# Keys projected first, stacking in halves between score units, late values in the selection

### What does this kernel compute?

```python
qkv = (x @ qkv_w + qkv_b).reshape(B, N, 3, H, dk)          # N 375, H 8, dk 16
q, k, v = (jnp.moveaxis(qkv, (2, 3), (0, 2))[i] for i in range(3))
scores = jnp.einsum('bhnd,bhmd->bhnm', q, k) * scale
M = jnp.max(scores, axis=-1) - jnp.mean(scores, axis=-1)
n_top = max(1, min(int(N * 0.25), N - 1))                  # 93
_, top_idx = jax.lax.top_k(M, n_top)
...                                                        # rows outside top_idx get a uniform softmax
out = jnp.einsum('bhnm,bhmd->bhnd', attn, v)
```

### What was edited?

Keys are projected ahead of queries, into bank 7, and queries into bank 6. The sum of x over its rows is accumulated into the last column of xT itself, so that the key projection's own last column gives the sum of keys; the separate matmul for it, and the two memsets of that column, are gone. A stacking step (8 matmuls) is now two steps of 4, keys and queries, each waiting for its own remainder. The value projection of batches 2 and 3 waits for a stack of batch 3 and stands in the selection; batch 3's goes to bank 4. The weights arrive as keys and queries in one transfer, values and query bias in the next. The orders are rewritten: among other things no score unit of batch 3 stands before `choose(0)` any more.

```diff
-P_ID, P_W, P_BQ, P_END = 0, 128, 128 + 3 * C, 129 + 3 * C
+P_ID, P_W, P_V, P_BQ, P_END = 0, 128, 128 + 2 * C, 128 + 3 * C, 129 + 3 * C
...
     "PE":
-    "... s2 s2 s2 a3 a2 s2 s2 s2 s2 a3 s2 a3 s2 s2 s2 a3 c0 c0 s3 c0 c0 c0 c0 c0 c0 c0 a3 c0 a3 s3 c0 c0 f0 f0 c0 ..."
+    "... s2 s2 a3 s2 s2 a3 s2 s2 a3 s2 s2 s2 a3 c0 a3 a3 a3 c0 c0 c0 c0 c0 c0 c0 c0 a2 c0 s3 a3 c0 c0 f0 f0 c0 ..."
     "DVE":
-    "... s2 s2 a3 k1 s2 a3 k0 s2 s2 s3 k0 c0 c0 c0 ..."
+    "... s2 s2 a3 s2 a3 k1 s2 k0 s2 s2 k0 c0 c0 c0 ..."
...
             sp.dma_start(early[:, 0:P_W], a["early"][:, 0:P_W]).then_inc(s_id, 16)
-            sp.dma_start(early[:, P_W:], a["early"][:, P_W:]).then_inc(s_w0, 16)
+            sp.dma_start(early[:, P_W:P_V], a["early"][:, P_W:P_V]).then_inc(s_w0, 16)
+            sp.dma_start(early[:, P_V:], a["early"][:, P_V:]).then_inc(s_wv, 16)
             sp.dma_start(sel_f[:], a["stacking"]).then_inc(s_stk, 16)
...
-                    pe.wait_ge(A["v"], b)
+                    pe.wait_ge(A["stack"], HP * b)
                 pe.wait_ge(A["xT"], b + 1)
-                mm(ps[:, 5, 0:NE], wqkv[:, 0:C], xT[u][:], start=True, stop=True).then_inc(A["q_proj"], 1)
-                mm(ps[:, 4, KSUM:KSUM + 1], wqkv[:, C:2 * C], xsum[:, b:b + 1], start=True, stop=True).then_inc(A["k_mean"], 1)
-                yield
-                if b:
-                    pe.wait_ge(A["stack"], HP * b)
-                mm(ps[:, 6, 0:NE], wqkv[:, C:2 * C], xT[u][:], start=True, stop=True).then_inc(A["k_proj"], 1)
+                mm(ps[:, 7, 0:NE], wqkv[:, C:2 * C], xT[u][:], start=True, stop=True).then_inc(A["k_proj"], 1)
+                yield
+                mm(ps[:, 6, 0:NE], wqkv[:, 0:C], xT[u][:], start=True, stop=True).then_inc(A["q_proj"], 1)
                 yield
                 if b == 0:
                     pe.wait_ge(s_sel, 1)
+                else:
+                    pe.wait_ge(A["v"], min(b, LATE_V))
                 for p0 in (0, 2):
-                    pe.wait_ge(A["q_lo"], b + 1)
-                    pe.wait_ge(A["k_lo"], b + 1)
                     if p0:
                         pe.wait_ge(A["stack"], HP * b + 2)
-                    for k, n in enumerate("qk"):
+                    for k, n in ((1, "k"), (0, "q")):
+                        pe.wait_ge(A[n + "_lo"], b + 1)
                         for part in range(2):
                             for p in (p0, p0 + 1):
...
-                    yield
-                pe.wait_ge(A["stack"], HP * b + 3)
+                        yield
+                pe.wait_ge(A["stack"], HP * (b if b < LATE_V else B - 1) + 3)
+                if b == 0:
+                    pe.wait_ge(s_wv, 16)
                 for t in range(NT):
-                    last = mm(ps[0:TP, 5, C * t:C * t + C], xT[u][:, TP * t:TP * t + TP], wqkv[:, 2 * C:3 * C], start=True, stop=True)
+                    last = mm(ps[0:TP, value_bank(b), C * t:C * t + C], xT[u][:, TP * t:TP * t + TP], wqkv[:, 2 * C:3 * C], start=True, stop=True)
...
-                fn(xT[u][:, 0:N], ps[:, 4, 0:N], ACT.Identity, accum_out=xsum[:, b:b + 1]).then_inc(A["xT"], 1)
+                fn(xT[u][:, 0:N], ps[:, 4, 0:N], ACT.Identity, accum_out=xT[u][:, N:N + 1]).then_inc(A["xT"], 1)
...
+                act.wait_ge(A["k_proj"], b + 1)
+                fn(kneg[:, b:b + 1], ps[:, 7, N:N + 1], ACT.Copy, scale=-1.0 / N).then_inc(A["kneg"], 1)
+                act.wait_ge(A["kneg"], b + 1)
+                fn(parts["k"][0][:], ps[:, 7, 0:NE], ACT.Identity, bias=kneg[:, b:b + 1]).then_inc(A["k_hi"], 1)
...
-                for n, bank, bias in (("q", 5, bqT), ("k", 6, kneg[:, b:b + 1])):
+                for n, bank, bias in (("k", 7, kneg[:, b:b + 1]), ("q", 6, bqT)):
```

More of the change, by code:

```diff
@@ L58 @@
 WARM = 4
-KSUM = 400
+LATE_V = 2
 WARM_ROUNDS = 4
-P_ID, P_W, P_BQ, P_END = 0, 128, 128 + 3 * C, 129 + 3 * C
+P_ID, P_W, P_V, P_BQ, P_END = 0, 128, 128 + 2 * C, 128 + 3 * C, 129 + 3 * C
 ATTENTION = "B0 B1 T0 T1 T2 T3 V0 T4 T5 V1 T6 T7 V2 E0 T8 D0 T9 V3 T10 T11 V4 V5 E1 D1 U0 O0 N0 N1".split()
@@ L217, in audio_tower @@
         xT = [sb(f"xT{u}", [128, NE]) for u in range(2)]
-        xsum = sb("xsum", [128, B])
         kneg = sb("kneg", [128, B])
@@ L307, in audio_tower @@
         s_lam_done = sem("s_lambda_scales")
-        s_end = sem("s_zero_columns")
+        s_wv = sem("s_value_weights_and_query_bias")
         s_one = sem("s_ones_of_shifts")
@@ L311, in audio_tower @@
         A = {n: sem("A_" + n) for n in
-             "x_turned xT k_mean kneg q_proj k_proj v_proj q_hi k_hi v q_lo k_lo pair stack scores maxed".split()}
+             "x_turned xT kneg q_proj k_proj v_proj q_hi k_hi v q_lo k_lo pair stack scores maxed".split()}
         T = {n: sem("T_" + n) for n in "turned rows chain mask".split()}
@@ L356, in readers_of_scores, with value_bank @@
             return max(0, n - 1 if n < UNITS * CHOICES[0][1] else n)
+        def value_bank(b):
+            return 4 if b == B - 1 else 5
         def choice_bank(g):
@@ L443, in project @@
                 if b == 0:
-                    pe.wait_ge(s_end, 2)
                     pe.wait_ge(s_w0, 16)
                 else:
-                    pe.wait_ge(A["v"], b)
+                    pe.wait_ge(A["stack"], HP * b)
                 pe.wait_ge(A["xT"], b + 1)
-                mm(ps[:, 5, 0:NE], wqkv[:, 0:C], xT[u][:], start=True, stop=True).then_inc(A["q_proj"], 1)
-                mm(ps[:, 4, KSUM:KSUM + 1], wqkv[:, C:2 * C], xsum[:, b:b + 1], start=True, stop=True).then_inc(A["k_mean"], 1)
+                mm(ps[:, 7, 0:NE], wqkv[:, C:2 * C], xT[u][:], start=True, stop=True).then_inc(A["k_proj"], 1)
                 yield
-                if b:
-                    pe.wait_ge(A["stack"], HP * b)
-                mm(ps[:, 6, 0:NE], wqkv[:, C:2 * C], xT[u][:], start=True, stop=True).then_inc(A["k_proj"], 1)
+                mm(ps[:, 6, 0:NE], wqkv[:, 0:C], xT[u][:], start=True, stop=True).then_inc(A["q_proj"], 1)
                 yield
@@ L468, in project @@
                                           start=(part == 0), stop=(part == 1))
-                                if k and part:
+                                if n == "q" and part:
                                     last.then_inc(A["pair"], 1)
-                    yield
-                pe.wait_ge(A["stack"], HP * b + 3)
+                        yield
+                pe.wait_ge(A["stack"], HP * (b if b < LATE_V else B - 1) + 3)
+                if b == 0:
+                    pe.wait_ge(s_wv, 16)
                 for t in range(NT):
-                    last = mm(ps[0:TP, 5, C * t:C * t + C], xT[u][:, TP * t:TP * t + TP], wqkv[:, 2 * C:3 * C], start=True, stop=True)
+                    last = mm(ps[0:TP, value_bank(b), C * t:C * t + C], xT[u][:, TP * t:TP * t + TP], wqkv[:, 2 * C:3 * C], start=True, stop=True)
                 last.then_inc(A["v_proj"], 1)
@@ L758, in project @@
                     act.wait_ge(A["pair"], HP * b)
+                act.wait_ge(A["k_proj"], b + 1)
[3 more added lines that the diff above has]
+                yield
                 if b == 0:
-                    act.wait_ge(s_w0, 16)
+                    act.wait_ge(s_wv, 16)
                 act.wait_ge(A["q_proj"], b + 1)
-                fn(parts["q"][0][:], ps[:, 5, 0:NE], ACT.Identity, bias=bqT).then_inc(A["q_hi"], 1)
-                yield
[L764 to L768, removed]
+                fn(parts["q"][0][:], ps[:, 6, 0:NE], ACT.Identity, bias=bqT).then_inc(A["q_hi"], 1)
                 yield
@@ L780, in project @@
                 act.wait_ge(A["v_proj"], b + 1)
-                fn(v4[b][0:TP, :, :, 1:1 + DK], ps[0:TP, 5, 0:NT * C].rearrange("p (t h d) -> p t h d", t=NT, h=H), ACT.Copy).then_inc(A["v"], 1)
+                fn(v4[b][0:TP, :, :, 1:1 + DK], ps[0:TP, value_bank(b), 0:NT * C].rearrange("p (t h d) -> p t h d", t=NT, h=H), ACT.Copy).then_inc(A["v"], 1)
                 yield
@@ L917, in _ @@
             g_.memset(mhalf[:], -0.5).then_inc(s_set, 1)
-            for u in range(2):
-                g_.memset(xT[u][:, N:NE], 0.0).then_inc(s_end, 1)
             for b in range(B):
@@ L983, in remainders @@
                 if b == 0:
-                    dve.wait_ge(s_w0, 16)
-                for n, bank, bias in (("q", 5, bqT), ("k", 6, kneg[:, b:b + 1])):
+                    dve.wait_ge(s_wv, 16)
+                for n, bank, bias in (("k", 7, kneg[:, b:b + 1]), ("q", 6, bqT)):
                     dve.wait_ge(A[n + "_hi"], b + 1)
```

### What did one profiled run look like?

The page is one execution under the profiler, slowest core; times in us unless marked ns, Lnnn a source line. Parts: engine busy times, 40 slices in busy tenths (PEclk is TensorE's granted clock), DMA queues, the critical chain, the costliest instruction groups (busy, mean ns, idle before and its releaser), DMA issues.

```text
span 296.3 us, 4161 instructions; the slowest of 8 cores (294.1 to 296.3 us)
## 1 busy us (share of the span) xinstructions
PE 262.5 (89%) x1434; PEld 182.5 (62%) x1434; DVE 172.6 (58%) x507; ACT 154.9 (52%) x337; POOL 27.9 (9%) x53
## 2 busy tenths in 40 slices
PE   6698898881599997899999899999999999999992
PEld 3454544541344533543554359879979989998991
DVE  0467767569986789788473645483737622541221
ACT  2333324232048585588588566856456556545550
POOL 7050100100000010211020210120100000000000
PEclk9755555555589799999999999999999999999998
DMA  4657900000000000000000004000310040004000
GB/s 105 137 147 276 270 26 1 0 1 2 0 0 0 2 0 0 2 1 0 2 0 0 3 2 104 2 0 0 60 60 3 2 104 15 0 0 107 13 2 14
DMA packets 9820, 10.85 MB, mean 37 GB/s; under 512 B 2068, under 2 KB 6408, under 8 KB 9800
## 3 DMA queue, kind: packets, MB, share of 16 engines
q1 hardware_dynamic: 9800, 10.59, 14.0%
HBM read 10.18 MB, written 0.41 MB: 36 GB/s over the span
## 4 chain that ended last, share of the span: by engine, by line
PE 75%; DVE 10%; ACT 10%; DMA 2%; issue 2%; SPq 0%; ACTq 0%
PE ps L699 14%; PE ps L713 14%; PE ps L487 6%; ACT ex L791 4%; DVE maxes L997 4%; PE ps L598 4%; PE ps L548 4%; PE ps L602 4%; PE ps L467 3%; PE ps L531 3%; PE ps L619 3%; PE ps L474 2%; DMA early<-in_early 2%; PE ps L449 2%; PE ps L454 2%; PE ps L427 2%
## 5 line engine op out<-in xcount | busy, mean ns | idle before, releaser
L895 ACT ACTIVATE moe_hidden<-ps,mb 128x188 f32<-128x188 f32 x128 | 45.6, 414 | 27.2 <-PE ps L699 27.0
L997 DVE TENSOR_REDUCE maxes<-ps 125x2 f32<-125x750 f32 x48 | 43.5, 935 | 23.4 <-PE ps L487 23.4
L699 PE MATMUL ps<-h2nT,mw 128*128 128x188 f32 x256 | 51.5, 325 | 0.0
L713 PE MATMUL ps<-moe_hidden,mw 128*128 128x188 f32 x256 | 50.6, 323 | 0.0
L713 PEld LDWEIGHTS ps<-moe_hidden,mw 128*128 128x128 f32 x256 | 42.2, 190 | 1.3
L791 ACT ACTIVATE ex<-ps 125x750 f32<-125x750 f32 x48 | 36.1, 796 | 13.0 <-PE ps L531 12.5
L699 PEld LDWEIGHTS ps<-h2nT,mw 128*128 128x128 f32 x256 | 41.9, 190 | 0.5 <-issue 0.2
L940 POOL TENSOR_TENSOR rstd<-veps,mhalf 94x2 f32<-94x2 f32 (+1 forms) x20 | 15.2, 758 | 185.9 <-DVE veps L1040 185.9
L1206 DVE TENSOR_TENSOR gated<-ps,gate_bc 128x188 f32<-128x188 f32 x28 | 9.9, 353 | 28.1 <-PE ps L713 28.0
L548 PE MATMUL ps<-ex,v 125*32 125x375 f32 x192 | 20.1, 490 | 0.0
L427 PE MATMUL ps<-ones_f 128*128 128x376 f32 x16 | 9.7, 755 | 10.6 <-DVE choose_work L1013 9.4
(11 more groups left out here) (174 smaller groups left out, 398.9 us busy)
## 6 DMA issues: line engine op xcount, KB each, us to landing
mw<-in_W SPq DMA_DIRECT2D x1, 2048.0 KB
gate_bc<-gate_scratch SPq DMA_DIRECT2D x4, 376.0 KB, 4.9
gate_bc<-gate_scratch SPq DMA_DIRECT2D x4, 282.0 KB, 4.4
x<-in_x SPq DMA_DIRECT2D x4, 187.5 KB
w<-in_ffn_w SPq DMA_DIRECT2D x2, 256.0 KB, 4.1
mask_rows_loaded<-in_consts SPq DMA_DIRECT2D x1, 384.0 KB, 5.8
gate_bc<-gate_scratch SPq DMA_DIRECT2D x4, 94.0 KB, 3.8
out<-h SPq DMA_DIRECT2D x4, 94.0 KB
```

The costliest lines, as they stand in the source:

```text
L699: last = mm(ps[:, ring_bank(done), NB * k:NB * k + NB], mw1[:, e, 128 * f:128 * f + 128], h2nT[b][:], start=True, stop=True)
L713: last = mm(ps[:, output_bank(b, e), 0:NB], mw2[:, e, f, :], mh[e % 2][:, f, :], start=(f == 0), stop=(f == NF - 1))
L895: fn(mh[e % 2][:, f, :], ps[:, ring_bank(2 * done + half), NB * k:NB * k + NB], ACT.Relu, bias=mb1[:, NF * e + f:NF * e + f + 1]).then_inc ...
L997: vv.tensor_reduce(maxes[0:TP, t, b, 2 * p:2 * p + 2], ps[0:TP, bank:bank + 2, 0:N], AX.X, ALU.max).then_inc(A["maxed"], 1)
```

### How long did it take before?

| | |
|---|---|
| median of 3 runs | 299.22 us (297.16 to 299.81) |
| profiled execution | 298.41 us, span of its slowest core 296.3 us |
| TensorE matmul busy | 262.5 us (89% of the span) |
| VectorE busy | 172.6 us (58%) |
| ScalarE busy | 154.9 us (52%) |
| granted TensorE clock, slowest core | 0.871 mean |
| chain that ended last | TensorE 75%, VectorE 10%, ScalarE 10% |

### What was predicted before the run?

TensorE at half clock was taken as the limit from about 12 to 80 us; 1.3 + 0.7 + 1.9 + 1.9 + 0.5 - 0.4 = 5.9 us off 299.2, stated as 293.5 us, range 290.0 to 297.5 us.

### Did it help?

The edit saved 0.8% of the run time.

The changed kernel took 296.57 us (median of 19 runs), the kernel before 299.02 us (median of 19 runs); the ratio is 0.992, with a 95% interval of 0.9903 to 0.9936. That is 2.45 us, where 5.7 us were forecast. Executions in which a disturbed die ran late are left out of every ratio here.

What follows compares the result with a forecast made beforehand.

Steps and rivals of the forecast that it cites:

- TensorE at half clock bounds the stretch before the selection: From about 12 to 80 us, at granted clock 0.50: work taken off TensorE before the first selection should move the selection.
- Late values: Batch 2's value projection, six matmuls in 1.49 us, goes into the selection, where TensorE idles: 1.3 us won.
- no separate key sums: Before the selection, three key-sum matmuls of 0.43 us each, half hidden under their neighbours, go away: 0.7 us won.
- fewer waits: TensorE waits 5.9 us before the selection for reductions to free score banks; stacking in halves returns a third, 1.9 us.
- an earlier start: At the start, keys first and a smaller weight transfer end the last remainder, over at 10.5 us, about 0.5 us earlier.
- No score unit of batch 3 before the first copy: VectorE no longer reduces a batch 3 unit between the transposes (through at 65.25 us) and its first selection copy: 1.9 us.
- Paid back later: One score unit and its reduction run later, costing 0.4 us at full clock.
- Everything behind moves along, as a TensorE chain at full clock: What follows the selection, again a TensorE chain at full clock, moves with the selection.
- The strongest way to the other side: Clock returns some 8 us later than about 83 us, attention there at half speed, end about 302.5 us; slower by over 1%: 0.06.

### Why the gain was less than half of the forecast

The forecast added five gains ahead of the first selection (6.3 us together) less 0.4 us paid back: 5.9 us in its sum, 5.7 us in the time it stated. The kernel got 2.45 us faster. **The main cause: on the slowest cores the first selection did come 6.2 us earlier, but behind it the gain was given back, 2.1 us on every core at full clock, by a score unit that was only postponed, and some 1 to 1.5 us more on the slowest core, by stretches at half clock in the attention.** A score unit is two TensorE matmuls and the VectorE maximum over them. The time from the first attention matmul to the end shows both losses:

| kernel, core | first attention matmul | end | between | clock in the attention |
|---|---|---|---|---|
| before, core 0 | 84.8 | 294.7 | 209.9 | full |
| before, core 6 (slowest) | 85.1 | 296.3 | 211.2 | half from 100.3 to 103.7 us |
| after, core 1 | 78.5 | 290.6 | 212.1 | full |
| after, core 0 (slowest) | 78.9 | 295.3 | 216.4 | half from 93.9 to 110.9 us |
| after, the unit put back, core 5 | 80.2 | 290.1 | 209.9 | full |
| before, only the unit taken out, core 7 | 82.9 | 294.9 | 212.0 | full |
| after, the unit's reduction moved ahead of the layer norm, core 3 | 77.4 | 288.5 | 211.1 | full |

Point by point:

- *TensorE at half clock bounds the stretch before the selection, so work taken off it moves the selection.* The total is right, its parts are not shown. Late values, no separate key sums, fewer waits and an earlier start were to give 1.3 + 0.7 + 1.9 + 0.5 = 4.4 us; the transposes ahead of the selection moved by 4.3 us. The single terms were not tried apart, and the trace has them otherwise: TensorE's busy time up to those transposes was 52.88 us before and 52.94 us after, though 2.0 us of work were to come off it, and its idle time shrank by 4.4 us, from 11.6 to 7.2 us. The waits of score matmuls for reductions alone fell by 4.3 us, where 1.9 us were expected back, and the first stacking matmul came 1.1 us earlier (10.65 to 9.54 us), where 0.5 us were expected. So the sum met the measurement in part by luck.
- *No score unit of batch 3 before the first copy: 1.9 us.* Right in size: from those transposes to the copy it took 2.65 us before and 0.84 us after, 1.8 us less.
- *Paid back later: 0.4 us at full clock.* This is the step that failed. It prices the unit as work, and the work cost about that, 0.6 us. It leaves out the wait: the unit's reduction stands in VectorE's order behind the layer norm of batch 0, and TensorE waits 1.46 us for it ahead of the second selection's transposes. Together that is 2.1 us, and all of it is lost before those transposes. With the unit put back the 209.9 us returned; with the unit alone taken out of the kernel before, 212.0 us appeared and the core ended where it had. So this part of the change won 1.8 us and lost 2.1 us at full clock. With the reduction moved ahead of the layer norm the wait went, but only 1.0 us of the 2.1 us came back (211.1 us).
- *Everything behind moves along, as a TensorE chain at full clock.* Wrong for the slowest core, and the time is that of the slowest of 8. In 7 runs of the kernel before with the spans of all cores, the slowest averaged 296.9 us and the median core 295.0 us; in 17 of the changed kernel it was 294.3 and 291.3 us. So the slowest core gained 2.6 us and the median core 3.7 us; in the profiled executions cores at full clock gained 4.1 us (294.7 to 290.6).
- *The strongest way to the other side: the clock comes back some 8 us late, and the kernel ends at about 302.5 us.* The right kind of risk at the wrong place, and priced too high. The clock came back 5 to 6 us earlier, at 74 to 77 us, and fell again in the attention. With the reduction moved ahead of the layer norm, the time from the first attention matmul to the end was 211.1 us at full clock, 212.9 us with 6.8 us at half clock and 216.4 us with 17.1 us: 1.8 and 5.3 us. By these, 8 us at half clock cost an estimated 2 to 2.5 us, where the forecast put 9. Longer or further stretches can cost that much, though: with the unit alone taken out of the kernel before the time rose by 1.3% to 303.28 us, though no work was added, and with only the warming matmuls begun two rounds earlier it was 303.86 us where it had been 297.59 us.

The half-clock stretches depend on what TensorE does at a place: with the reduction moved ahead of the layer norm six of 8 cores fell at about 94 us, and one extra matmul of 0.9 us some 3 us ahead of it left none there. They depend on the moment too: with the clock back earlier and the same work there, only two of the six cores then at full clock fell at 94 us. The extra matmul did not make the kernel faster than the changed one (ratio 0.9912), since a core fell at 118 us and ended at 294.5 us. How long a fall lasts goes with its moment as well: in the changed kernel and in the one with the reduction moved, a fall at 93.5 us lasted 3.4 us, three at 93.6 to 93.9 us lasted 17.1 us, and four at 94.1 to 94.3 us lasted 6.8 us. It stays open what decides a fall and its length, and which order is free of them all.

The Trainium skill, "TensorE: Matmul & The Clock Gate", in its section "What's actually happening", says that the gate's observation runs free and does not start anew with a kernel, so that the point of a change varies. The traces agree that the point varies: in the changed kernel the clock came back between 74.0 and 77.0 us on 8 cores whose first attention matmuls lie within 0.7 us of each other (78.2 to 78.9 us). The same section has activity release the clock, in two levels. Every clock record here is 1.00 or 0.50; but TensorE had been busy 7.22 of the 8 us up to 94 us when core 0's clock fell.

### What carries over to other kernels?

A unit of work taken out of the way of a stage has to be priced where it lands, on every engine that handles it: find the instruction that reads its result, what stands ahead of it there, and who waits for it. On eight cores the time is that of the worst one, so look at the spans and clocks of all cores, compare cores at full clock to see what an order is worth, and count the half-clock stretches apart; here they cost 1 to 14 us on a core and moved with every reordering. More warming is not safer by itself: begun two rounds earlier, it cost 6 us. And a sum that comes out is no proof of its terms.

### What was not expected of the hardware?

- The clock fell while TensorE was busy: 7.22 of the 8 us up to 94 us on core 0 of the changed kernel, with no wait longer than 0.4 us in them, and it stayed down through 8.00 of 8 us busy.
- It came back out of the selection's warming matmuls and fell again 6.8 us later on 3 of 8 cores, once these began two rounds earlier. With four rounds no core of the changed kernel did so.
- With four rounds of warming every fall in the attention lasted about 3.4, 6.8 or 17 us; with six rounds there were also falls of 27.3 and 37.5 us. With the reduction moved ahead of the layer norm, a core with a fall of 6.8 us at 94 us ended at 291.5 us and one of 17 us at 295.2 us, against 288.5 us for a core with none; 1.8 and 5.3 us of these differences are the clock's, the rest is a first attention matmul that came 1.2 to 1.4 us later.
